# Router logits computed from the layer output and the stored normalized rows, in a graph layer with a routed MLP on one Trainium2 core

## What was changed

The mean of each router row is taken off (rw minus rw_mean) before the weights are turned. With centred weights the mean of a node's row drops out of the product, so that, with std the root of the first variance plus eps, std * (xn . rw) + (h . rw) is the logit of x1 before it is divided by x1's own deviation. The division is the same for all 8 logits of a node, so the two best are picked without it, and only the difference that goes into the softmax is multiplied by rstd. PE makes the first product from xnT (bank 4) and the second from oT (bank 2); x2 is no longer turned. The fillers between the layer and the logits are gone. x2 is normalized and stored in two parts of five tiles, and the shift of the second part is computed within the selection. W1_l no longer lies over the raw weights, so the first expert piece is loaded earlier. Two of the six splits of expert 0, low(0) and low(1), run between the evacuations of the last full chunk of the layer.

```diff
-    X1_BANKS, X2_BANKS = (0, 1, 5), (3, 4, 7)
-    PARTS = [(0, 3), (3, 6), (6, 8), (8, NT)]
+    X1_BANKS = (0, 1, 5)
+    PARTS = [(0, HALF), (HALF, NT)]
-        W1_l = at("W1_l", O_RAW, [KD, D], F32R)
-        x2T = at("x2T", O_G + 56 * KB, [4, KD, P])
+        W1_l = at("W1_l", O_G + 72 * KB, [KD, D], F32R)
...
+            sp.wait_ge(s_w12l, 1)
+            load_gu(0, 0)
             sp.wait_ge(s_w12l, 2)
             load_gu(0, 1)
             sp.wait_ge(s_ul, NC * KD)
             load_gu(0, 2)
-            sp.wait_ge(s_l1, NC * KD)
-            load_gu(0, 0)
             sp.wait_ge(s_x1, NT)
...
# ScalarE
                 for c in range(a, b):
-                    if c not in X2_DVE:
-                        act.activation(xn[:, c, :], x_sb[:, c, :], ACT.Identity, bias=shift[:, c:c + 1],
-                                       scale=rstd[:, c:c + 1]).then_inc(s_x2a, 1)
...
-                while turned < upto:
-                    token(turned)
-                    turned += 1
+                    act.wait_ge(s_xlog, c + 1)
+                    act.activation(xn[:, c, :], x_sb[:, c, :], ACT.Identity, bias=shift[:, c:c + 1],
+                                   scale=rstd[:, c:c + 1]).then_inc(s_x2a, 1)
+                act.wait_ge(s_x2a, b)
+                act.dma_start(xrows(x2_dram, a, b), xn[:, a:b, :]).then_inc(s_x2d, 16)
...
# VectorE
+            dve.wait_ge(s_vec, 80)
+            link(dve.tensor_reduce(rw_mean[:, :], rw[:, :], AX.X, ALU.add))
+            link(dve.tensor_scalar(rw_mean[:, :], rw_mean[:, :], -1.0 / D, None, ALU.mult))
+            dve.tensor_scalar(rw[:, :], rw[:, :], rw_mean[:, 0:1], None, ALU.add).then_inc(s_rwc, 1)
+            fresh(dve.tensor_tensor(std[:, :], mv[:, :, 1], rstd[:, :], ALU.mult))
...
-            def second(n):
+            def second(n, between=None):
...
+                    if between is not None and m in (0, 2):
+                        between(m // 2)
...
-                second(n - 1)
+                second(n - 1, (lambda q: low(q, 0)) if n == NC - 1 else None)
...
-            for c in X2_DVE:
-                dve.tensor_scalar(xn[:, c, :], x_sb[:, c, :], rstd[:, c:c + 1], shift[:, c:c + 1],
-                                  ALU.mult, ALU.add).then_inc(s_x2v, 1)
-            for c in X2T_DVE:
-                token(c)
-            low(0, 0)
...
+            dve.wait_ge(s_xlog, NT)
+            link(dve.tensor_tensor(Lx[:, :, :], ps[:, 4, 0:NT * NX].rearrange("p (c e) -> p c e", e=NX), spread(std[:, :]),
+                                   ALU.mult))
             dve.wait_ge(s_log, NT)
-            link(dve.tensor_copy(L[:, :, :], ps[:, 2, 0:NT * NX].rearrange("p (c e) -> p c e", e=NX)))
+            link(dve.tensor_tensor(L[:, :, :], Lx[:, :, :], ps[:, 2, 0:NT * NX].rearrange("p (c e) -> p c e", e=NX), ALU.add))
...
                 if k == 0:
+                    dve.wait_ge(s_std2, len(PARTS))
+                    shifts(*PARTS[-1]).then_inc(s_shift2, 1)
...
+            dve.tensor_tensor(wt[:, 0, :], wt[:, 0, :], rstd[:, :], ALU.mult).then_inc(s_d, 1)
...
-            low(1, 0)
...
# TensorE
-            keep_warm(18)
+            def logits(source, bank, c):
+                for k in range(KD):
+                    last = pe.matmul(ps[:, bank, c * NX:(c + 1) * NX], source(c, k), rwT[:, k, :],
+                                     start=(k == 0), stop=(k == KD - 1))
+                return last
+            def of_rows(c):
+                logits(lambda c, k: xnT[:, c, k, :], 4, c).then_inc(s_xlog, 1)
+            def of_layer(c):
+                logits(lambda c, k: oT[:, k, c * P:(c + 1) * P], 2, c).then_inc(s_log, 1)
...
-            for c in range(NT):
-                if c >= 3:
-                    keep_warm(10 if c == HALF else 3)
-                turn_layer(c)
-                if NT - 4 <= c < NT - 4 + LEAD:
-                    turn_token(c - (NT - 4))
-                elif c >= NT - 4 + LEAD:
-                    token_and_logits(c - (NT - 4 + LEAD))
-            for c in range(4 - LEAD, NT):
-                token_and_logits(c)
+            pe.wait_ge(s_rwt, 1)
+            for c in range(HALF):
+                of_rows(c)
+            for c in range(3):
+                turn_layer(c)
+            for c in range(3, NT):
+                if c + 2 < NT:
+                    of_rows(c + 2)
+                of_layer(c - 3)
+                turn_layer(c)
+            for c in range(NT - 3, NT):
+                of_layer(c)
```

More of the change, by code:

```diff
@@ L158, in gnn_moe_program @@
         rwT = sb("rwT", [P, KD, NX])
+        rw_mean = sb("rw_mean", [NX, 1])
+        std = sb("std", [P, NT])
+        Lx = sb("Lx", [P, NT, NX])
         bst = sb("bst", [P, KD, NC, 6])
@@ L215, in gnn_moe_program @@
         s_oTt, s_x1, s_var2, s_std2, s_shift2 = sems("s_oTt s_x1 s_var2 s_std2 s_shift2")
-        s_x2a, s_x2v, s_x2d = sems("s_x2a s_x2v s_x2d")
-        s_x2t, s_x2ca, s_x2cv, s_log = sems("s_x2t s_x2ca s_x2cv s_log")
+        s_x2a, s_x2d = sems("s_x2a s_x2d")
+        s_rwc, s_rwt, s_xlog, s_log = sems("s_rwc s_rwt s_xlog s_log")
         s_d, s_ex, s_M, s_rank = sems("s_d s_ex s_M s_rank")
@@ L520, in _ @@
                                    scale=bsc[:, 1, m:m + 1]).then_inc(s_bna, 1)
[L521 to L527, removed]
             for q, (a, b) in enumerate(PARTS):
@@ L697, in _ @@
                                            op0=ALU.add, op1=ALU.mult))
+            dve.wait_ge(s_vec, 80)
[3 more added lines that the diff above has]
+            fresh(dve.tensor_tensor(std[:, :], mv[:, :, 1], rstd[:, :], ALU.mult))
             dve.wait_ge(s_tps, 3)
             fresh(dve.tensor_copy(vecT[:, :, :], ps[:, 7, 0:4 * KD].rearrange("p (t k) -> p t k", t=4)))
-            fresh(dve.tensor_copy(rwT[:, :, :], ps[:, 7, 4 * KD:4 * KD + KD * NX].rearrange("p (k e) -> p k e", k=KD)))
             settled()
@@ L743, in _ @@
             add(1, 1, 1)
+            dve.wait_ge(s_tps, 4)
+            dve.tensor_copy(rwT[:, :, :], ps[:, 3, 0:KD * NX].rearrange("p (k e) -> p k e", k=KD)).then_inc(s_rwt, 1)
             dve.wait_ge(s_spanv, 1)
@@ L784, in hidden_low, with low @@
                                       uT_h[:, n % 2, m, 0:w].bitcast(F32), ALU.subtract).then_inc(s_ul, 1)
-            def second(n):
+            def low(q, e):
+                dve.wait_ge(s_wh, e * PARTW + (q + 1))
+                dve.tensor_tensor((gu_l + dn_l)[q][:, :], raw[:, q % SRING, :], (gu_h + dn_h)[q][:, :].bitcast(F32),
+                                  ALU.subtract).then_inc(s_wl, 1)
+            def second(n, between=None):
                 lo, w = CHUNKS[n]
@@ L831, in x1_moments @@
                 moments(c)
[L833 to L837, removed]
             residual(0)
-            due = None
             for q, (a, b) in enumerate(PARTS):
@@ L845, in _ @@
                     x1_moments(c)
-                    if due is not None:
+                    if q and c == a:
                         dve.wait_ge(s_std2, q)
-                        shifts(*due).then_inc(s_shift2, 1)
-                        due = None
+                        shifts(*PARTS[q - 1]).then_inc(s_shift2, 1)
                 variances(a, b).then_inc(s_var2, 1)
[L851 to L854, removed]
-            for c in X2_DVE:
-                dve.tensor_scalar(xn[:, c, :], x_sb[:, c, :], rstd[:, c:c + 1], shift[:, c:c + 1],
-                                  ALU.mult, ALU.add).then_inc(s_x2v, 1)
-            for c in X2T_DVE:
-                token(c)
[L861 to L865, removed]
-            low(0, 0)
             def spread(v):
@@ L882, in _ @@
                 if k == 0:
+                    dve.wait_ge(s_std2, len(PARTS))
+                    shifts(*PARTS[-1]).then_inc(s_shift2, 1)
                     link(dve.scalar_tensor_tensor(out=L2[:, :, :], in0=M1[:, :, :], scalar=FAR, in1=L[:, :, :],
                                                   op0=ALU.mult, op1=ALU.add))
-            dve.tensor_tensor(wt[:, 0, :], v12[:, 1, :], v12[:, 0, :], ALU.subtract).then_inc(s_d, 1)
+            fresh(dve.tensor_tensor(wt[:, 0, :], v12[:, 1, :], v12[:, 0, :], ALU.subtract))
             fresh(dve.tensor_tensor(M1[:, :, :], M1[:, :, :], spread(valid[:, :]), ALU.mult))
@@ L1094, in _ @@
             pe.wait_ge(s_vec, 80)
[L1095 to L1098, removed]
+            turn(7, 0, vecs[:, :], 4 * KD).then_inc(s_tps, 1)
             for g, (a, b) in enumerate(GROUPS):
@@ L1109, in _ @@
             pe.wait_ge(s_xntc, NT)
+            pe.wait_ge(s_rwc, 1)
+            for k in range(KD):
+                last = turn(3, k * NX, rw[:, k * P:(k + 1) * P], NX)
+            last.then_inc(s_tps, 1)
             unit = pe.alloc_register("unit")
```

## What the kernel has to compute

```python
# N = 1250 nodes, E = 20000 edges, D = 512, H = 1024, 8 experts, top 2
xn = layernorm(x)                                     # no gain, no offset
agg = segment_sum(relu(xn[src] + edge_attr), dst)
h = relu((xn + agg) @ W1 + b1) @ W2 + b2
h = xn + h
h = (h - h.mean(0)) * rsqrt(h.var(0) + eps) * gamma + beta   # over the nodes
x1 = x + h
x2 = layernorm(x1)
logits = x2 @ router_w.T                              # 1250 x 8
vals, idx = top_k(logits, 2);  w = softmax(vals)
y = sum over the 2 experts of w * (silu(x2 @ w_gate[e]) * (x2 @ w_up[e])) @ w_down[e]
out = x1 + y
```

## The kernel as it stood

| what | us |
|---|---|
| time, median of 3 runs (774.57 to 777.75) | 777.25 |
| the profiled execution, its own time | 776.03 |
| its span | 774.0 |
| busy in the span: PE / VectorE (DVE) / ScalarE (ACT) / GpSimd (POOL) | 692.0 / 468.6 / 358.5 / 252.9 |
| mean granted clock of TensorE | 0.958 |
| last wide product of the layer, and the first filler block of 18 | from 317.32 |
| first turn of the layer output | 322.05 |
| last filler block before the logits are complete, 3 matmuls | from 334.28 |
| second store of x2 is issued | 342.24 |
| copy of the logits out of PSUM | 349.73 |
| first gather of x2 rows | 365.19 |
| first product of the MLP | 372.87 |

### One profiled run, no edit

The page is one execution under the profiler, slowest core; times in us unless marked ns, Lnnn a source line. Parts: engine busy times, 40 slices in busy tenths (PEclk is TensorE's granted clock), DMA queues, the critical chain, the costliest instruction groups (busy, mean ns, idle before and its releaser), DMA issues.

```text
span 774.0 us, 11882 instructions
## 1 busy us (share of the span) xinstructions
PE 692.0 (89%) x3331; PEld 538.6 (70%) x3332; DVE 468.6 (61%) x801; ACT 358.5 (46%) x406; POOL 252.9 (33%) x242
## 2 busy tenths in 40 slices
PE   0565899899999899994999999999999999999994
PEld 0432444344444788782897998989989899898993
DVE  7485969778887444768765654536555365554420
ACT  2485867778675341461362543425424254242410
POOL 1577777777730000000402504115042150421301
PEclk9979989999999899985999999999999999999998
DMA  8989999999992013063656734637346373462100
GB/s 293 354 261 403 400 402 405 402 401 404 403 389 103 1 55 107 4 224 109 220 186 215 242 110 168 210 135 243 108 159 219 135 246 109 149 227 81 43 1 34
DMA packets 72592, 161.80 MB, mean 209 GB/s; under 512 B 6361, under 2 KB 39145, under 8 KB 67576
## 3 DMA queue, kind: packets, MB, share of 16 engines
q1 hardware_dynamic: 51808, 98.52, 35.9%
q0 software_dynamic: 17888, 57.63, 20.3%
q10 hardware_dynamic: 2872, 5.37, 2.0%
HBM read 148.63 MB, written 13.51 MB: 209 GB/s over the span
## 4 chain that ended last, share of the span: by engine, by line
PE 68%; POOL 9%; DVE 8%; issue 6%; DMA 4%; ACT 2%; DVEq 2%; ACTq 0%; POOLq 0%
PE ps L1077 18%; PE ps L1081 17%; PE ps L1079 17%; PE ps L1125 11%; POOL xg L357 9%; PE ps L1071 3%; DMA xg<-xn_rows,srcT 2%; DVE stats L642 1%; PE ps L1220 1%; DVEq L729 1%; DVE onehot L734 1%; DVE gu_l L864 1%; DMA x_sb<-in_x_dram 1%; DVE dn_l L864 1%; DMA xn_rows<-xn 1%
## 5 line engine op out<-in xcount | busy, mean ns | idle before, releaser
L1125 PE MATMUL ps<-ea,onehot 128*128 128x512 f32 (+1 forms) x386 | 185.0, 629 | 32.5 <-DVE onehot L734 32.1
L357 POOL DMA_INDIRECT xg<-xn_rows,srcT x157 | 149.9, 955 | 69.6 <-issue 46.6
L1077 PE MATMUL ps<-rT_h,gu_h 128*128 128x352 f32 x512 | 165.3, 323 | 0.5 <-DVE rT_l L949 0.5
L1081 PE MATMUL ps<-rT_h,gu_l 128*128 128x352 f32 x512 | 165.6, 323 | 0.0
L1079 PE MATMUL ps<-rT_l,gu_h 128*128 128x352 f32 x512 | 164.8, 322 | 0.0
L1125 PEld LDWEIGHTS ps<-ea,onehot 128*128 128x128 f32 (+1 forms) x386 | 73.5, 199 | 113.6 <-issue 102.3
L398 POOL DMA_INDIRECT out_dram<-y_sb,target x24 | 25.7, 1072 | 284.2 <-DVE y_sb L966 281.2
L710 DVE TENSOR_TENSOR ea<-ea,ps 128x1024 f32<-128x1024 f32 (+1 forms) x79 | 92.2, 1208 | 25.4 <-ACT ps L461 25.4
L461 ACT COPY ps<-xg 128x1024 f32<-128x1024 f32 (+1 forms) x79 | 77.7, 1005 | 60.7 <-DMA xg<-xn_rows,srcT 31.7
L1077 PEld LDWEIGHTS ps<-rT_h,gu_h 128*128 128x128 f32 x512 | 96.2, 188 | 1.5 <-DVE rT_l L949 1.0
L1081 PEld LDWEIGHTS ps<-rT_h,gu_l 128*128 128x128 f32 x512 | 97.1, 190 | 0.0
(11 more groups left out here) (189 smaller groups left out, 856.8 us busy)
## 6 DMA issues: line engine op xcount, KB each, us to landing
ea<-in_edge_attr_dram SPq DMA_DIRECT2D x39, 1024.0 KB, 8.0
raw<-in_L_ffn_w_gate_dram SPq DMA_DIRECT2D x32, 512.0 KB, 3.8
raw<-in_L_ffn_w_up_dram SPq DMA_DIRECT2D x32, 512.0 KB, 5.4
raw<-in_L_ffn_w_down_dram SPq DMA_DIRECT2D x32, 512.0 KB, 4.3
xg<-xn_rows,srcT POOLq DMA_INDIRECT x157, 8.3
x_sb<-in_x_dram SPq DMA_DIRECT2D x3, 768.0 KB, 6.8
xn_rows<-xn ACTq DMA_DIRECT2D x3, 768.0 KB
out_dram<-x_sb SPq DMA_DIRECT2D x1, 2304.0 KB
```

The source lines that it names most:

```text
L357: pool.indirect_dma_start(xg[0:parts, g % RING, j, :], None, xn_dram[:, :], bass.IndirectOffsetOnAxis(ap=srcT[0:parts, g, j:j + 1], axis=0 ...
L1077: pe.matmul(o, lh, rh, start=first, stop=False, skip_group_check=True)
L1081: ins = pe.matmul(o, ll, rh, start=False, stop=last, skip_group_check=True)
L1125: pe.matmul(acc, onehot[0:parts, j, :], ea[0:parts, r, j, :], start=(j == 0), stop=(j == width - 1)).then_inc(s_seg, J // width)
```

## Timing with the edit

Run time went up by 0.62%.

The changed kernel took 781.26 us (median of 5 runs, 780.40 to 781.98) against 776.62 us for the kernel before (774.57 to 777.75): ratio 1.0062, 95% interval 1.0045 to 1.0079. It is slower by 4.6 us where a gain of about 10 us was forecast.

The account below looks back on a forecast made before the run. VectorE was to pace until PE's clock fell near 326 us, then PE. L 11.0 us earlier, less 0.5 us for shift and first product and 0.2 us for splits: 10.3 us, giving 767; predicted 766.5 us, range 762 to 771.

Parts of the forecast that it names:

- That x2 leaves the path: Between layer and logits: products need only layer output and stored rows; x2's normalization, turning and copies leave the serial chain.
- The price of a group of products: Narrow logit products on PE at the low clock: 0.82 us a group, from 4.93 / 6.
- the forecast clock: PE's clock between layer and logits: falls near 326 us, with VectorE pacing until then and PE from the seventh tile on.
- the forecast 338.7: Start of L, the selection: 338.7 us instead of 349.73, 11.0 us gained.
- The full-clock price: Narrow logit products at clock 1.00: eight products cost 0.79 us; if the clock holds, 2 us more are gained.
- When the clock falls: PE between layer and logits: the fall comes about 9 us after the last wide product at 317.3, near 326.
- The named alternative: PE between layer and logits: the clock falls at 322 and 5.5 us are lost again; no separate chance given.
- The way to end slower that was named: Clock fall at 322 plus a gather held over 7 us by stores and loads: about 779; slower overall 0.03.
- The chain behind L: From the selection's start onward: keeps its lengths, apart from 0.5 us for the added shift and first product.
- the added shift: Extra shift step: takes 0.5 us together with the first product.
- The early splits: Expert splits moved into the layer: cost 0.2 us against the last batch statistics, otherwise only fill idle VectorE time.
- The stores ahead of the gathers: Row gathers before the MLP: earlier expert loads share DMA queues with both stores and may hold them 1 to 3 us.

## Afterwards

### Why the prediction was wrong

**The cause.** The change makes PE the only limit between the layer and the logits and in the same step takes away the fillers that kept its clock up: from the batch norm factors to the logits it took 34.0 us instead of 29.7. From the last layer product (316.0 us) to the logits (352.7 us) PE worked 36.7 us without a pause, some 31 us of them at a granted clock of 0.50 (318.2 to 325.0 and 328.4 to 352.7). With two fillers ahead of every group of narrow products the clock stayed at 1.00 in the profiled execution, and the same work together with 40 fillers took 29.6 us (316.05 to 345.66). The fillers are about 8.6 us of that (0.216 us each), so the work alone is, by this estimate, about 21 us. The low clock thus cost about 16 us, more than the 11.4 us by which that 21 us undercuts the 32.4 us that the old order took for the same stretch (317.3 to 349.7). In the kernel before, taking out the fillers alone cost 4.1 us (780.72 against 776.66 for the kernel before run beside it). The amount of work counts too: with the ten groups of products on the stored rows moved out of the stretch, ahead of the edge stage, and still no fillers, the 34.0 us became 26.7 at nearly the same mean clock (0.54 against 0.55), and the kernel took 777.34 us.

**That x2 leaves the path: right.** The logits need only the layer output and the stored rows, and the selection begins with the last group on the layer output. With the products on the stored rows moved ahead of the edge stage and fillers kept, the way from the batch norm factors to L (the first operation of the selection) fell from 29.7 to 19.6 us, and the kernel took 772.90 us.

**The price of a group of products: wrong, and by itself enough.** The prediction divided 4.93 us by 6 and put a group of four products at 0.82 us on the low clock. It took each record of the trace for one product. The 24 records are three groups of 8, so a group is 4.93 / 3 = 1.64 us: each f32 product appears as two records, and the trace of the kernel before has 80 of them for the 40 products of its ten tiles. A tile with two groups and a turn costs 4.16 us, not 2.6, on the low clock, and about 2.1 us, not about 1.2, at full clock. VectorE, at 1.19 us a tile, therefore sets the pace at neither level. With this one term set right and the forecast clock kept, I estimate L near 350 us (three turns until 323.4, two tiles at 2.1 us, three at 4.16, two at 2.6 and three groups at 1.64), which is the old 349.73: the whole gain was in the wrong divisor, 11.5 of the 14.1 us between the forecast 338.7 and the measured 352.77. The full-clock price had the same fault: 0.79 us for 8 records was taken for eight products, and is one group of four. Both prices were half of what they should be, so comparing them with each other could not show it; the count of the records could.

**When the clock falls: wrong.** The forecast took the delay from the kernel before, where 8.4 us of turns and narrow products lay between the last filler (335.1) and the fall (343.5), and put the fall at 326. In the changed kernel the clock fell at 318.2, 2.2 us after the last wide product, returned from 325.0 to 328.4 and fell for good. By the estimate above, the other 2.5 us of the 14.1 go to this. The named alternative, a fall at 322 with 5.5 us lost, was nearer; its price came from the same divisor. The way to end slower that was named needed a gather held by over 7 us as well; the kernel ended slower with no gather held. One delay read from one trace was no measure: with the logits left as before and only the weights' place and the splits changed, the clock fell at 340.3 already, and L came at 351.76, 2.0 us later than in the kernel before, with the same PE program.

**The chain behind L: right in sum.** 23.4 us against 23.1; the added shift, 0.3 us, is within it. The early splits cost one PE wait of 0.28 us in the layer, near the 0.2 forecast; the kernel before has no such wait.

**The stores ahead of the gathers: did not act here, but do once L is early.** In the changed kernel the gather followed the slot table (368.05) in 0.5 us, but the margin was only 1 us: the second store of x2, issued at 358.50, took 8.5 us and landed at 367.0. With the clock held by two fillers ahead of every group the gather began 3.0 us behind the table, and with the products on the stored rows early and fillers 3.9 us, for a store of 1280 KB of x2 that took 11.8 and 12.7 us beside the store of the sums and the expert loads. In all three kernels the store was issued about 9.6 us ahead of the table; only its duration differs. That the transfers beside it stretch it is argued and was not tested. The forecast of 1 to 3 us was fair in kind.

**After the logits: not foreseen and not settled.** The changed kernel needs 402.9 us from the first MLP product to the end instead of 401.1. About 1.7 us are a dip of the clock to 0.50 (417.2 to 420.6) behind a wait of PE of 1.8 us for the next rows, which is 0.3 us longer than before. The dip stands in the traces of three of the five kernels with the new logits and in none of the three with the old ones. The weights' place and the splits alone brought neither the dip nor a time apart from before (ratio 1.0010, 0.9990 to 1.0031). What decides it stays open.

The Trainium skill, in "TensorE: Matmul & The Clock Gate", section "What's actually happening", says that the default state is throttled and activity releases the throttle. The trace agrees in that the low level came back once the wide products had ended (at 318.2 us); but here PE was busy in 5.00 of 5 us at 0.50, so the busy row of a profile does not tell that the clock holds. The Trainium skill, in "FP8 and Floating Point Precision", section "TensorE Precision Notes", says that true FP32 takes 4 passes through the array. The trace agrees in so far as each f32 product 8 columns wide shows as two records; how many passes lie in a record no run here shows. The price is not one of columns: such a record took 0.10 us at full clock (0.81 / 8), one of an f32 turn 128 columns wide 0.12 us (0.48 / 4).

### What to carry to other kernels

Work that looks useless may hold the clock: before fillers are dropped or replaced by narrow products, price the whole stretch at both clock levels, since a shorter program at half rate can be the longer one. Before a group of instructions is priced from a trace, compare the count of its records with the count of instructions in the code (here 80 records for 40 f32 products); a wrong count halves the price at both clocks alike. When a chain is shortened at its front, look at what runs beside it toward the same end, here the last store of x2. In the old order it was issued at 342.2 us, 23 us ahead of the gather; in the two kernels whose logits came earlier it was issued 9.6 us ahead of the slot table, took 11.8 and 12.7 us, and so held the gather back by 2.5 and 3.4 us.

### What the runs showed of the hardware

A PE without an idle moment ran at a granted clock of 0.50 for 24 us while it did turns of 128 columns and products of 8 columns in f32 (329 to 353 us). Three fillers of 512 columns to each 16 narrow records and a turn did not keep the clock up (0.50 from 330 us on in the profiled run of 788.8 us; other runs took from 777 to 797 us); two fillers to each 8 narrow records did (1.00 from 316 to 345 us in the profiled run of 776.4 us), though one of its twelve runs took 798.5 us. From the last wide matmul to the fall of the clock it took 2.2, 5.2 and 8.4 us in three traces, so one of them forecasts no other. Four turns took 0.44 to 0.49 us at full and 0.95 us at half clock, 8 narrow records 0.79 to 0.81 and 1.64 us. A wait of PE of 1.8 to 1.95 us in the MLP was followed by about 3 us at half clock in three traces and by none in two others.
